# Attention over a history: the steps of a half as separate transfers on two queues, the last step in two parts

## The diff under test

1. The steps of a half are never one transfer. For halves 9 to 24 SyncE issues the first step and ScalarE the second, each on its own queue; elsewhere SyncE issues both.
2. The second step of every half with half % 4 == 3 (the last step of the run among them) goes in two parts of 800 KB with semaphores of their own, and its scores begin when the first has landed. To make a part contiguous, the order in the buffer is now pairs, tiles, elements (it was tiles, pairs, elements), and the operand of the sums takes every fourth block of the turned history.
3. The masks come as one transfer for window 0 and one for all other windows (before: eight, one for each two windows).
4. TensorE's sums of a half are done as blocks 0 to 4 ahead of the next scores and block 5 with the rest behind them (before 0 and 1, then 2 to 5), ScalarE reads the sums of a half before it places the next weights, and `raw` is one buffer and not two.
5. In the last window VectorE turns the last step in two parts with the last weights between them, TensorE sums the last two steps separately, each into a PSUM bank of its own, and the turning of the sums is split by half and by step: what is ready is turned early.

The diff, cut of small hunks (buffer declarations, the host's layout of the masks):

```diff
-FIRST_SINGLE = 10
+FIRST_PAIR, FIRST_SINGLE = 9, 25
...
-        hist = sb("hist", [P, 2 * STEPS, TILES, PAIRS, L])
+        hist = sb("hist", [P, 2 * STEPS, PAIRS, TILES, L])
...
+        def last_sums(i):
+
+            return sums[:, i * (PAIRS + 1):(i + 1) * (PAIRS + 1), 1, :]
...
+            def load_part(half, i, h):
+
+                step, n = half % 4 * 2 + i, STEP // 2
+                at = (2 * i + h) * n
+                arrived = loaded[step // STEPS][step % STEPS] if h == 1 else first_loaded if half == 0 else half_loaded
+                sp.dma_start(hist[:, step, 2 * h:2 * h + 2].rearrange("p r t l -> p (r t l)"),
+                             history[half, :, at:at + n]).then_inc(arrived, 16)
+
             def load_step(half, i):
                 step = half % 4 * 2 + i
-                sp.dma_start(hist[:, step].rearrange("p t r l -> p (t r l)"),
+                sp.dma_start(hist[:, step].rearrange("p r t l -> p (r t l)"),
                              history[half, :, i * STEP:(i + 1) * STEP]).then_inc(loaded[step // STEPS][step % STEPS], 16)
 
-            def load_pair(half):
-
-                step = half % 4 * 2
-                sp.dma_start(hist[:, step:step + 2].rearrange("p s t r l -> p (s t r l)"),
-                             history[half]).then_inc(pair_loaded[half % 4], 16)
-
-            def tell_pair(half):
-                sp.wait_ge(pair_loaded[half % 4], (half // 4 + 1) * 16 - (16 if half % 4 < 2 else 0))
-                for i in range(2):
-                    step = half % 4 * 2 + i
-                    sp.sem_inc(loaded[step // STEPS][step % STEPS], 16)
-
-            def load_masks(k):
-
-                sp.dma_start(msk[:, 2 * k:2 * k + 2, :].rearrange("p w l -> p (w l)"), mask[k]).then_inc(msk_loaded, 16)
+            def load_half(half):
+                load_step(half, 0)
+                if half % 4 == 3:
+
+                    load_part(half, 1, 0)
+                    load_part(half, 1, 1)
+                else:
+                    load_step(half, 1)
+
+            def load_masks(first, end):
+                sp.dma_start(msk[:, first:end, :].rearrange("p w l -> p (w l)"), mask[:, first * L:end * L]).then_inc(msk_loaded, 16)
 
             sp.dma_start(w_s[:].rearrange("a k d -> a (k d)"), weights).then_inc(weights_loaded, 16)
             sp.dma_start(tgt_t[:, 0:FIRST], target_t[:, 0:FIRST]).then_inc(tgt_first_loaded, 16)
-
-            n = STEP // 2
-            for h, arrived in ((0, first_loaded), (1, loaded[0][0])):
-                sp.dma_start(hist[:, 0, 2 * h:2 * h + 2].rearrange("p t r l -> p (t r l)"),
-                             history[0, :, h * n:(h + 1) * n]).then_inc(arrived, 16)
+            load_part(0, 0, 0)
+            load_part(0, 0, 1)
             load_step(0, 1)
-            load_masks(0)
+            load_masks(0, 1)
             load_step(1, 0)
             sp.wait_ge(loaded[0][0], 16)
             load_step(1, 1)
-            sp.wait_ge(loaded[0][1], 16)
-            load_pair(2)
+
+            sp.wait_ge(msk_placed, 1)
+            load_masks(1, WINDOWS)
+            load_step(2, 0)
+            sp.wait_ge(loaded[0][2], 16)
+            load_step(2, 1)
             sp.wait_ge(loaded[0][3], 16)
-            load_pair(3)
+            load_half(3)
             for half in range(4, 2 * WINDOWS):
-                if 2 <= half - 2 < 2 * FIRST_SINGLE:
-                    tell_pair(half - 2)
-                if half % 4 == 0:
-
-                    sp.wait_ge(msk_placed, half // 2 - 1)
-                    load_masks(half // 4)
 
                 sp.wait_ge(ctx_done, half - 2)
-                if half < 2 * FIRST_SINGLE:
-                    load_pair(half)
+                if FIRST_PAIR <= half < FIRST_SINGLE:
+                    load_step(half, 0)
                 else:
-                    load_step(half, 0)
-                    load_step(half, 1)
+                    load_half(half)
...
+            def read_last_sums(i):
+                act.wait_ge(ctx_done, 2 * WINDOWS + 1 + i)
+                nc.scalar.copy(last_sums(i), ps_c[1 - i][:, 0:(PAIRS + 1) * SQ].rearrange("p (k c) -> p k c", c=SQ)).then_inc(last_sums_read, 1)
 
             def read_sums(w, u):
                 act.wait_ge(ctx_done, 2 * w + u + 2)
...
                 act.wait_ge(csum_done, w + 2)
                 nc.scalar.copy(csum_t[:, p], ps_turn[0:2 * SQ, 0:P]).then_inc(csum_read, 1)
 
-            def window(w, p, pair):
+            def load_second(half, slot):
+
+                step = slot * 2 + 1
+                src = history[bass.ds(half, 1)].rearrange("o p n -> (o p) n")
+                arrived = loaded[step // STEPS][step % STEPS]
+                if slot == 3:
+                    n = STEP // 2
+                    for h in range(2):
+                        act.dma_start(hist[:, step, 2 * h:2 * h + 2].rearrange("p r t l -> p (r t l)"),
+                                      src[:, (2 + h) * n:(3 + h) * n]).then_inc(arrived if h == 1 else half_loaded, 16)
+                else:
+                    act.dma_start(hist[:, step].rearrange("p r t l -> p (r t l)"), src[:, STEP:2 * STEP]).then_inc(arrived, 16)
+
+            def window(w, p, loads=False):
                 last = isinstance(w, int) and w == WINDOWS - 1
-                place_mask(w, pair)
+                place_mask(w)
                 if not (last or isinstance(w, int) and w == 0):
                     place_g(w + 1, 1 - p)
                 read_scores(w, 0)
                 read_sums(w - 1, 1)
+                if loads:
+                    load_second(w * 2 + 3, (2 * p + 3) % 4)
                 place_weights(w, 0)
                 read_scores(w, 1)
+                read_sums(w, 0)
+                if loads:
+                    load_second(w * 2 + 4, (2 * p + 4) % 4)
+                read_csum(w - 1, 1 - p)
 
                 place_weights(w, 1, GROUPS // 2 if last else GROUPS)
-                read_csum(w - 1, 1 - p)
-                read_sums(w, 0)
 
             act.dma_start(const[:], consts).then_inc(const_loaded, 16)
             act.dma_start(tgt_t[:, FIRST:B // 2], target_t[:, FIRST:B // 2]).then_inc(tgt_rest_loaded, 16)
...
             act.wait_ge(g_kept, 6)
             place_g(1, 1)
             act.wait_ge(w_placed, 1)
-            window(0, 0, 0)
-            with act.Fori(0, WINDOWS // 2 - 1) as k:
-                window(k * 2 + 1, 1, k)
-                window(k * 2 + 2, 0, k + 1)
+            window(0, 0)
+            window(1, 1)
+            window(2, 0)
+            first, end = (FIRST_PAIR - 3) // 2, (FIRST_SINGLE - 3) // 2
+            with act.Fori(first // 2, end // 2) as k:
+                window(k * 2 + 1, 1, True)
+                window(k * 2 + 2, 0, True)
+            with act.Fori(end // 2, WINDOWS // 2 - 1) as k:
+                window(k * 2 + 1, 1)
+                window(k * 2 + 2, 0)
             last = WINDOWS - 1
-            window(last, 1, last // 2)
-            read_sums(last, 1)
+            window(last, 1)
+            for i in range(2):
+                read_last_sums(i)
             read_csum(last, 1)
...
+            def turn_rest(p, s):
+                return nc.vector.transpose(turned_rest[:, s], hist[:, p * STEPS + s, :, :, MAIN:L].rearrange("p r t l -> p t r l"))
+
+            def turn_part(p, s, h):
+                n = 2 * TILES
+                return nc.vector.transpose(turned[:, s, h * n:(h + 1) * n].rearrange("p n j c -> p n (j c)"),
+                                           hist[:, p * STEPS + s, 2 * h:2 * h + 2].rearrange("p r t l -> p (r t) l")[:, :, 0:MAIN])
+
+            def w_last(k, p, s):
+                return isinstance(k, int) and k == WINDOWS // 2 - 1 and p == 1 and s == STEPS - 1
+
+            def place_last_weights():
+
+                dve.wait_ge(at_done, 2 * WINDOWS)
+                for g in range(GROUPS // 2, GROUPS):
+                    rows = slice(g * SQ, (g + 1) * SQ)
+                    last = nc.vector.tensor_scalar(w_all[rows, 1, :, :, g].rearrange("p j t r -> p (j t) r"),
+                                                   ps_at[rows, 0:(JS + 1) * SQ].rearrange("p (n r) -> p n r", r=8), 0.0, None, ALU.max)
+                last.then_inc(last_placed, 1)
+
             def turn(k, p, s):
                 w = k * 2 + p
                 dve.wait_ge(loaded[p][s], (k + 1) * 16)
+                if p == 1 and s == STEPS - 1:
+                    dve.wait_ge(half_loaded, (k + 1) * 16)
 
                 ge(dve, ctx_done, 2 * w + s // 2)
-                nc.vector.transpose(turned_rest[:, s], hist[:, p * STEPS + s, :, :, MAIN:L])
-                nc.vector.transpose(turned[:, s].rearrange("p n j c -> p n (j c)"),
-                                    hist[:, p * STEPS + s].rearrange("p t r l -> p (t r) l")[:, :, 0:MAIN]).then_inc(turned_done, 1)
+                turn_rest(p, s)
+                if w_last(k, p, s):
+                    turn_part(p, s, 0)
+                    place_last_weights()
```

(115 more changed lines are left out.)

5 lines of the change are left out of this document (3 added, 2 removed).

## The program it belongs to

```python
B, L, D, A = 2048, 200, 64, 128
Q = target_item @ W_q                                   # [B, A]
K = jnp.einsum('bld,da->bla', history_sequence, W_k)
V = jnp.einsum('bld,da->bla', history_sequence, W_v)
scores = jnp.einsum('ba,bla->bl', Q, K) / SCALE         # SCALE = A ** 0.5
scores = scores * mask[:, 0, :].astype(scores.dtype)
attention = jax.nn.relu(scores)
out = jnp.einsum('bl,bla->ba', attention, V)
out = out @ W_o + target_item                           # [B, D]
```

## The kernel as it stood

| | before |
|---|---|
| median of 3 runs | 270.62 us (270.6 to 272.07) |
| time of the profiled execution | 270.85 us |
| its span in the profile | 269.1 us |
| busy: TensorE, VectorE, ScalarE, GpSimd | 229.7, 232.5, 89.6, 85.0 us |
| DMA moved | 107.89 MB, mean 401 GB/s |
| hist<-history on the chain that ended last | 63% |
| TensorE on that chain | 19% |

### Its profile

How to read it: one execution, slowest core, us unless ns; L and a number is a source line. 1 busy time by engine, 2 the same in 40 slices (tenths; PEclk the granted TensorE clock), 3 DMA queues, 4 the chain that set the end, 5 groups by cost and what they waited for, 6 DMA issues and landing times.

```text
span 269.1 us, 12880 instructions
## 1 busy us (share of the span) xinstructions
PE 229.7 (85%) x5800; PEld 152.1 (57%) x5800; DVE 232.5 (86%) x144; ACT 89.6 (33%) x266; POOL 85.0 (32%) x165
## 2 busy tenths in 40 slices
PE   3797696799997899878977998999889898889985
PEld 2354463576665566555655566756556564556553
DVE  6778488499999999899989999999989799898970
ACT  3430421434343422334343223434243331423321
POOL 9011024061515124150514316160514225051510
PEclk9999889999999999999999999999999999999998
DMA  7999999999999999999999999999999999999900
GB/s 237 415 428 444 426 440 429 377 434 434 426 438 426 430 430 430 434 426 434 422 425 442 430 412 424 426 426 426 424 426 424 428 428 421 426 426 428 406 21 10
DMA packets 8793, 107.89 MB, mean 401 GB/s; under 512 B 976, under 2 KB 2512, under 8 KB 3024
## 3 DMA queue, kind: packets, MB, share of 16 engines
q1 hardware_dynamic: 8496, 107.22, 94.2%
q10 hardware_dynamic: 288, 0.55, 0.6%
HBM read 107.24 MB, written 0.52 MB: 401 GB/s over the span
## 4 chain that ended last, share of the span: by engine, by line
DMA 63%; PE 19%; POOL 7%; issue 7%; ACT 1%; SPq 1%; POOLq 0%; DVE 0%
DMA hist<-history 63%; PE ps_c L395 9%; PE ps_score L387 6%; POOL sums L202 2%; PE ps_at L424 2%; POOL sums L206 2%; ACT sums L270 1%; POOL att L195 1%; POOL sums L208 1%; PE ps_c L413 1%; PE ps_turn L434 1%; PE ps_out L452 1%; POOL sums L210 1%; PE ps_turn L442 0%; ACT w_all L256 0%
## 5 line engine op out<-in xcount | busy, mean ns | idle before, releaser
L332 DVE STREAM_TRANSPOSE turned<-hist 128x3072 f32<-128x3072 f32 x63 | 210.1, 3335 | 0.0
L387 PE MATMUL ps_score<-hist,g_cols 128*32 128x200 f32 x2048 | 102.3, 339 | 26.3 <-SPq L128 13.6
L395 PE MATMUL ps_c<-turned,w_all 128*32 128x256 f32 x1584 | 104.1, 385 | 4.2 <-issue 3.3
L387 PEld LDWEIGHTS ps_score<-hist,g_cols 128*32 128x32 f32 x2048 | 64.3, 111 | 52.6 <-DMA hist<-history 15.6
L395 PEld LDWEIGHTS ps_c<-turned,w_all 128*32 128x32 f32 x1584 | 50.4, 111 | 36.0 <-issue 7.9
L256 ACT ACTIVATE w_all<-ps_at 32x224 f32<-32x224 f32 x126 | 43.8, 348 | 30.2 <-PE ps_at L424 28.0
L263 ACT COPY raw<-ps_score 128x200 f32<-128x200 f32 x32 | 10.4, 325 | 106.5 <-PE ps_score L387 106.5
L331 DVE STREAM_TRANSPOSE turned_rest<-hist 128x128 f32<-128x128 f32 x63 | 18.1, 288 | 25.7 <-PE ps_c L413 10.5
L193 POOL TENSOR_TENSOR att<-raw,msk_rest 128x32 f32<-128x32 f32 x32 | 8.1, 252 | 90.9 <-ACT raw L263 90.9
L424 PEld LDWEIGHTS ps_at<-const,att 128*32 128x32 f32 x1792 | 19.8, 110 | 9.4 <-POOL att L195 8.6
L202 POOL TENSOR_TENSOR sums<-sums,const 128x640 f32<-128x640 f32 x15 | 18.9, 1259 | 16.7 <-ACT sums L270 16.7
(11 more groups left out here) (49 smaller groups left out, 71.0 us busy)
## 6 DMA issues: line engine op xcount, KB each, us to landing
hist<-history SPq DMA_DIRECT2D x18, 3200.0 KB, 15.1
hist<-history SPq DMA_DIRECT2D x27, 1600.0 KB, 15.7
hist<-history SPq DMA_DIRECT2D x2, 800.0 KB, 7.5
msk<-mask SPq DMA_DIRECT2D x8, 200.0 KB, 8.0
tgt_t<-target_t ACTq DMA_DIRECT2D x1, 448.0 KB, 4.0
out<-tgt_t SPq DMA_DIRECT2D x1, 448.0 KB, 4.5
w_s<-weights SPq DMA_DIRECT2D x1, 128.0 KB, 2.4
const<-consts ACTq DMA_DIRECT2D x1, 85.0 KB, 2.6
```

The costliest lines, as they stand in the source:

```text
L332: nc.vector.transpose(turned[:, s].rearrange("p n j c -> p n (j c)"), hist[:, p * STEPS + s].rearrange("p t r l -> p (t r) l")[:, :, 0:MAI ...
L387: op = nc.tensor.matmul(ps_score[u][t * COLS:(t + 1) * COLS, 0:L], g_cols[:, p, t, s * PAIRS + r, :], hist[:, p * STEPS + s, t, r], start= ...
L395: nc.tensor.matmul(ps_c[u][t * COLS:(t + 1) * COLS, 0:CU], w_all[:, u, j, t].rearrange("p g r -> p (g r)"), turned[:, 2 * u:2 * u + 2, t * ...
```

## Timing with the edit

Change in run time: +1.1%.

The changed kernel takes 274.28 us (median of 4 runs, 273.5 to 274.75) against 271.31 us for the kernel before (4 runs, 270.6 to 272.07). The ratio is 1.011, with a 95% interval of 1.0082 to 1.0138: it is slower by 1.1%.

A forecast was written before the change was run, and what follows sets the result against it. The prediction took the history transfers, which fill the DMA engines, to bound the kernel. From 270.6 us it took 1.6 us off for the tail and added 0.2 us for the stream: 269.2 us, range 267.0 to 271.4.

The forecast's parts named there:

- the stream can only change through its rate: History transfers: bytes stay the same, so only the rate could change the stream; forecast 0 to 0.3 us worse.
- rival for slower: Halves 9 to 24: two queues reach only 420 GB/s, 2.9 us more, 272.0 us; slower by over 1% had chance 0.12.
- The stream's own term: History stream up to the last load: 0 to 0.3 us worse, entered in the sum as 0.2 us more.
- the loss of pairs: Halves 3 to 8 become single steps in one queue, costing about 1% of their 46 us, 0.5 us.
- let the two queues give it back: Halves 9 to 24 on two queues: assumed 431 GB/s, returning about as little over five halves that were single already.
- The tail's term: Serial tail after the last load: 0.8 + 0.2 + 0.9 - 0.3, about 1.6 us less.
- The 0.8 us for scores on the first 800 KB: Tail: the last step's scores (1.56 us) are half done when the second 800 KB lands, 0.8 us sooner.
- the bound: Whole kernel: history transfers keep the 16 DMA engines full at 431 and 426 GB/s, with VectorE at 94% close behind.

## Looking back

### Why the prediction was wrong

**Main cause.** The prediction gave 269.2 us, 267.0 to 271.4, and the kernel took 274.28, a ratio of 1.011. The second queue did it. With all history sent through SyncE's queue and everything else as changed, the kernel took 271.46 us, ratio 1.0022 (0.9999 to 1.0045). Two queues bring the same bytes at the same rate, but not in the order in which the engines take the steps. It begins at half 9, the first whose second step goes on ScalarE's queue: that queue is empty, so the step overtakes half 8, which is issued 7 us earlier and still stands in SyncE's queue. Step 19 landed at 79.62 us, step 17 at 87.79, where step 17 was scored at 80.14 before. TensorE waited 4.28 us and VectorE 3.73 and 3.06 us, while the DMA engines moved 417 GB/s. It goes on as long as both queues are used: from step 33 to step 49 each step on ScalarE's queue landed 2.7 to 6.0 us later than in the kernel with one queue, SyncE's steps at the same time or sooner. The last of them, step 49, landed at 208.18 instead of 204.06, and step 51 came only 2.9 us behind it, with 7.3 us of work between their scores. That left a backlog (the time from the landing of a half's second step to the start of its scores) of 4.47 us at half 25. It fell by only 0.4 us a half, since halves land every 7.7 us and are worked off in 7.3. At the last landing 2.12 us of it were left, and those stood in front of the serial tail.

**That time to pay back decides** was shown by moving the two queues. Used for halves 9 to 16 only they cost 0.34% (271.93 us), for halves 17 to 24 only 1.62% (274.40 us; 1.2% by the medians), with as many transfers in the second queue. In the first the last scores began 0.27 us before the last landing, in the second 1.99 us after it.

**The step that failed** is "the stream can only change through its rate". The prediction asked how many GB/s two queues reach and took 431. It never asked in which order the steps land, and put nothing down for engines that wait for one step while the next is already there. Its rival for slower, a lower rate of two queues at 272.0 us, was the wrong mechanism as well: the rate was 425 GB/s from 60 to 160 us and 426 from 164 to 250, in the changed kernel and in the same kernel with one queue.

**The sum, term by term.** Forecast were 0.2 us more for the stream and 1.6 us less for the tail, 1.4 us less in all. Between the two profiled executions the last load came 1.03 us later, the backlog took 2.07 us and the chain behind the scores was 0.55 us shorter, 2.55 us more in all. (Another 0.7 us of the distance between 269.2 and 274.28 is the starting point: the kernel before had a median of 271.31 us beside the changed one, and the forecast started from 270.6.)

**The stream's own term was mis-sized.** 0.2 us was forecast for the loss of pairs. The last load came 1.03 us later in the changed kernel, 1.66 us later with all steps in one queue, and 1.31 us later in the kernel before with its pairs of halves 4 to 19 sent as single steps and nothing else changed. Pairs land every 7.61 us and single steps every 3.85, so a half takes 0.09 us more. The prediction did the sum for six halves only, and let the two queues give it back.

**The tail's term was too big.** 1.6 us was forecast. Measured from the start of the last scores, the new tail takes 12.22 us (12.23 with one queue) and the old one 12.77: 0.55 us less. After the weights the last half step's turning on VectorE (1.78 us) is as long as TensorE's sums of the step before it (1.52 us and the rest), and the sums of the last step (1.52 us) still follow. The 0.8 us for scores on the first 800 KB came to 0.2 to 0.3 us at best: with one queue, TensorE was busy until about 257.7 with five of the six blocks of the sums that now stand ahead of those scores, and the last part landed at 257.89. With two queues the engines were late anyway, and early scores were worth nothing. Together the new tail gave 0.8 us with one queue (12.01 us from the last landing instead of 12.82).

**Right** were the bound (the DMA engines stayed full, at 425 GB/s), and that the tail would become shorter; but a gain of 0.55 us stood against 1.03 us of later landing and 2.07 us of backlog.

**What stays open** is why the changed kernel loses more from two queues than the kernel before, which lost 0.39% with two queues for halves 9 to 24 and 0.09% with halves 17 to 24. The traces show two differences. The kernel before had half 8 in SyncE's queue as one transfer with rows twice as long, and lost 2.2 us at the entry instead of 7.7; that it is the pair which protects was not tried alone. And with the order of work of the kernel before, TensorE scores a step before VectorE turns it: with two queues for halves 9 to 24 its backlog was 1.3 us at half 25 and not 4.5, and nothing was left at the end, while in the changed kernel TensorE waited 14.5 us in all for masked scores and paid back 0.4 us a half. But the old order does not bring the time back. With the old split of the sums the changed kernel took 274.37 us (1.0112): its scores had no backlog at the end, but the DMA engines had run dry after the entry, down to 147 GB/s, and the last load came at 260.55. With both engines' old orders it took 273.60 us (1.0118), and the one profile, of its fastest execution, doesn't explain that. Without the parts of 800 KB it took 273.05 us (1.0065), which may be a few tenths of a per cent better.

### What to carry to other kernels

Where a stream fills the DMA engines and its consumers take it in order, a second queue can't bring more bytes, but it can bring them in the wrong order; look at the landing time of each transfer beside the time its consumer starts, not at the GB/s. Steps can come late in this way all the time that two queues are used, not only at the first. The backlog that is left when the queues are one again is paid back only by the difference between the pace of arrival and that of work, here 0.4 us a half, so the same use of two queues costs little early and much late. A tail can be shortened only if the engines reach it without a backlog, and work placed ahead of its first instruction takes back what an earlier arrival gives.

### What the runs showed of the hardware

The two queues shared the DMA engines by the number of rows, not by bytes. In the profile each row of a partition is one packet, of 12,800 bytes for a whole step and 6,400 for a part. Beside SyncE's steps (12.8 KB a partition) a step of ScalarE's took 7.7 us (113.32 to 120.99, 120.99 to 128.69), twice the 3.85 us that it takes alone. A part of 800 KB (6.4 KB a partition) took 5.8 us beside such a step (128.69 to 134.51), three times the 1.92 us that it takes alone: a third of the rate, where the other queue's rows were twice as long. The view of the DMA queues of the changed kernel from 128.7 to 134.5 us, SyncE's queue first, shows nearly as many packets in both, but not as many bytes:

```profile
q1 hardware_dynamic: 140, 1.59, 65.1%
q10 hardware_dynamic: 158, 0.90, 37.2%
```

The view of the tile hist in the changed kernel for the two parts that ScalarE issued near 149 us, the second of which held VectorE for 3.4 us:

```profile
L292 ACTq DMA_DIRECT2D hist<-history x2: 339/342/345, 148.9 to 149.4; - x2
...
  DVE turned_rest L358: 3.4, 1
...
DMA to landing us min/median/max: 17.9/20.1/22.2
```

The Trainium skill, on the page "DMA: Bandwidth & Descriptors", section "Queues, rings and completion order", says that each engine goes round between the queues that have work, one packet of several descriptors from each. The trace agrees that the turns go by packets and not by bytes, with 140 against 158 packets in the stretch above; how many a queue has in one turn it does not show.

Pairs of steps, 25.6 KB a partition, moved at 431 GB/s (the kernel before, 60 to 160 us) and single steps at 425 to 426, with the DMA share at 1.01 in both.
